# A recommender network on one core: a new order of steps, a single DRAM copy of the pair products, half as many scratch writes

## What was changed

- Order: in blocks 1 to 3 the layer-1 steps follow the transposes of their tiles, with layer 2 and 3 of the block before between them; 12 steps of layer 1 instead of 8 stand ahead of `gram`. Between `gram` and the first `pair` step stand four steps (block 0) or five (before: four or nine). The first transposes of the next block stand behind `h1`.
- The products are written to DRAM once (32 rows per partition, 1 MB a block); before, the first 16 rows were written a second time (0.5 MB). Pair rows are read for 31 partitions instead of 32; `gc` is zeroed once, and the weights of the pairs are put in rows to match.
- The scratch write stands behind every second gather.

```diff
+    def steps_with_previous(n):
+        yield ("tr", n, 1)
+        yield from emb(n, 0, 2)
+        yield from l2(n - 1, 0)
+        for m in range(2, KP):
+            yield ("tr", n, m)
+            yield from (l2(n - 1, m - 1) if m <= 4 else l3(n - 1, m - 5) if m < 7 else emb(n, 11, 12))
+            yield from emb(n, 2 * m - 2, 2 * m if m < KP - 2 else 2 * m - 1) if m < 7 else ()
...
-            for k in range(4):
-                yield from emb(n, k, k + 1)
-                yield ("tr", n, k + 2)
-                yield from l2(n - 1, k)
-            yield from emb(n, 4, 5)
-            yield ("tr", n, 6)
-            yield from emb(n, 5, 6)
-            yield ("tr", n, 7)
-            yield from l3(n - 1, 0)
-            yield from l3(n - 1, 1)
-            yield from emb(n, 6, 8)
+            yield from steps_with_previous(n)
         yield ("gram", n)
-        if n == 0:
-            yield from emb(n, 12, 13)
-        else:
-            yield from emb(n, 8, 11)
+        yield from emb(n, 12, 14)
         yield ("move", n)
         if n > 0:
             yield from l3(n - 1, 2)
-            yield from emb(n, 11, 14)
-        else:
-            yield from emb(n, 13, 14)
+        yield from emb(n, 14, 15)
         yield ("pairs", n)
-        yield from emb(n, 14, 16)
+        yield from emb(n, 15, 16)
...
-                    sp.dma_start(gd[:, 0:F, :], dg[:]).then_inc(s_gdw, 16)
-                    sp.dma_start(gd[:, F:GROW, :], dg[:, 0:F // 2, :]).then_inc(s_gdw, 16)
+                    sp.dma_start(gd, dg[:]).then_inc(s_gdw, 16)
...
-                                      ap=[[(GROW + 1) * QB, F], [F * GROW * QB, 4], [1, CROSS * QB]])
+                                      ap=[[(F + 1) * QB, F - 1], [F * F * QB, 4], [1, CROSS * QB]])
...
-                                gaps += 1
-                                nc.gpsimd.iota(gap[:], [[1, 96]], base=0,
-                                               channel_multiplier=0).then_inc(s_gap, 1)
-                                pool.wait_ge(s_gap, gaps)
+                            gaps += 1
+                            nc.gpsimd.iota(gap[:], [[1, 96]], base=0,
+                                           channel_multiplier=0).then_inc(s_gap, 1)
+                            pool.wait_ge(s_gap, gaps)
...
+            nc.vector.memset(gc[:], 0.0).then_inc(s_gczero, 1)
```

More of the change, by code:

```diff
@@ L15 @@
 CROSS = 4
-GROW = F + F // 2
 OT = 125
@@ L44, in l3 @@
         yield ("out", n, k)
+    def steps_with_previous(n):
[6 more added lines that the diff above has]
+            yield from emb(n, 2 * m - 2, 2 * m if m < KP - 2 else 2 * m - 1) if m < 7 else ()
     yield ("tr", 0, 0)
-    yield ("tr", 0, 1)
     for n in range(BLOCKS):
         if n == 0:
-            for m in range(2, KP - 1):
-                yield from emb(n, 2 * m - 4, 2 * m - 2)
+            for m in range(1, KP - 2):
+                yield from emb(n, 2 * m - 2, 2 * m)
                 yield ("tr", n, m)
+            yield ("tr", n, 6)
             yield from emb(n, 10, 11)
-            yield ("tr", n, KP - 1)
+            yield ("tr", n, 7)
             yield from emb(n, 11, 12)
         else:
-            for k in range(4):
-                yield from emb(n, k, k + 1)
-                yield ("tr", n, k + 2)
-                yield from l2(n - 1, k)
-            yield from emb(n, 4, 5)
-            yield ("tr", n, 6)
-            yield from emb(n, 5, 6)
-            yield ("tr", n, 7)
-            yield from l3(n - 1, 0)
-            yield from l3(n - 1, 1)
-            yield from emb(n, 6, 8)
+            yield from steps_with_previous(n)
         yield ("gram", n)
-        if n == 0:
-            yield from emb(n, 12, 13)
-        else:
-            yield from emb(n, 8, 11)
+        yield from emb(n, 12, 14)
         yield ("move", n)
@@ L75, in schedule @@
             yield from l3(n - 1, 2)
-            yield from emb(n, 11, 14)
-        else:
-            yield from emb(n, 13, 14)
+        yield from emb(n, 14, 15)
         yield ("pairs", n)
-        yield from emb(n, 14, 16)
+        yield from emb(n, 15, 16)
         yield ("pair", n, 0)
-        if n + 1 < BLOCKS:
-            yield ("tr", n + 1, 0)
         yield ("pair", n, 1)
         yield ("pair", n, 2)
-        if n + 1 < BLOCKS:
-            yield ("tr", n + 1, 1)
         yield ("pair", n, 3)
@@ L91, in schedule @@
             yield from l3(n - 1, 3)
+        if n + 1 < BLOCKS:
+            yield ("tr", n + 1, 0)
     for k in range(4):
@@ L111, in used_after, with grams_before @@
         return STEP[item] + 1
+    def grams_before(*item):
+        return sum(o[0] == "gram" for o in ITEMS[:ITEMS.index(item)])
     def outs_before(item):
         return sum(ITEMS.index(o) < ITEMS.index(item) for o in OUTS)
-    gd = nc.dram_tensor("gram_scratch", [4 * F, GROW, QB], fp32, kind="Internal").ap()
+    gd = nc.dram_tensor("gram_scratch", [4 * F, F, QB], fp32, kind="Internal").ap()
     ctx = ExitStack()
@@ L179, in recsys_kernel @@
         s_gc = sem("s_gc")
+        s_gczero = sem("s_gczero")
         s_gchi = sem("s_gchi")
@@ L252, in _ @@
                     sp.wait_ge(s_dgv, GROUPS * (n + 1))
-                    sp.dma_start(gd[:, 0:F, :], dg[:]).then_inc(s_gdw, 16)
-                    sp.dma_start(gd[:, F:GROW, :], dg[:, 0:F // 2, :]).then_inc(s_gdw, 16)
+                    sp.dma_start(gd, dg[:]).then_inc(s_gdw, 16)
                 if kind == "move":
-                    sp.wait_ge(s_gdw, 32 * (n + 1))
+                    sp.wait_ge(s_gdw, 16 * (n + 1))
                     if n > 0:
                         sp.wait_ge(s_gclo, n)
+                    else:
+                        sp.wait_ge(s_gczero, 1)
                     for kk in range(4):
                         src = bass.AP(tensor=gd.tensor, offset=(CROSS * kk + 1) * QB,
-                                      ap=[[(GROW + 1) * QB, F], [F * GROW * QB, 4], [1, CROSS * QB]])
-                        sp.dma_start(gc[F * kk:F * (kk + 1), :, :, :].rearrange("i c s q -> i c (s q)"),
+                                      ap=[[(F + 1) * QB, F - 1], [F * F * QB, 4], [1, CROSS * QB]])
+                        sp.dma_start(gc[F * kk:F * (kk + 1) - 1, :, :, :].rearrange("i c s q -> i c (s q)"),
                                      src).then_inc(s_gc, 16)
@@ L369, in _ @@
                     if n > 0:
-                        act.wait_ge(s_gdw, 32 * n)
+                        act.wait_ge(s_gdw, 16 * n)
                     gram_copies(n)
@@ L451, in _ @@
                     if n > 0:
-                        dve.wait_ge(s_gdw, 32 * n)
+                        dve.wait_ge(s_gdw, 16 * n)
                     gram_copies(n)
@@ L522, in layer2 @@
                         pe.wait_ge(s_sig, 4 * n)
-                    grams = GROUPS * (n + 1)
-                    pe.wait_ge(s_dga, grams)
-                    pe.wait_ge(s_dgv, grams)
+                    pe.wait_ge(s_dga, GROUPS * grams_before("l2", n, k))
+                    pe.wait_ge(s_dgv, GROUPS * grams_before("l2", n, k))
                 for c in range(4):
@@ L540, in layer3 @@
                     pe.wait_ge(s_sig, 4 * n + k - 1)
-                    if n + 1 < BLOCKS:
-                        pe.wait_ge(s_dga, GROUPS * (n + 2))
-                        pe.wait_ge(s_dgv, GROUPS * (n + 2))
+                    pe.wait_ge(s_dga, GROUPS * grams_before("l3", n, k))
+                    pe.wait_ge(s_dgv, GROUPS * grams_before("l3", n, k))
                 for c in range(H2 // P):
@@ L577, in pair_rows @@
             shift = CROSS * kk + t + 1
-            for i in range(F if shift < F // 2 else F // 2):
-                a, b = sorted(2 * (j % KT) + j // KT for j in (i, (i + shift) % F))
+            for i in range(F - 1):
+                at = (i, i + shift) if i + shift < F else (i + shift - F, i + 1)
+                a, b = sorted(2 * (j % KT) + j // KT for j in at)
                 rows[t, F * kk + i] = F * D + a * F - a * (a + 1) // 2 + b - a - 1
```

## What the kernel has to compute

```python
e = emb_tables[jnp.arange(F)[None, :], x]        # B, F, D = 1024, 32, 64; V = 1000
gram = jnp.einsum('bid,bjd->bij', e, e)
iu, ju = jnp.triu_indices(F, k=1)
cross = gram[:, iu, ju]                          # 496 per sample
h = jnp.concatenate([e.reshape(B, F * D), cross], axis=1)
h = jax.nn.relu(h @ W1 + b1)                     # 2544 -> 1024
h = jax.nn.relu(h @ W2 + b2)                     # 1024 -> 512
return jax.nn.sigmoid(h @ W3 + b3)               # 512 -> 1000
```

## The kernel as it stood

| | before |
|---|---|
| median of the runs | 560.76 us |
| profiled execution: time / span | 564.25 us / 562.5 us |
| busy: TensorE products / weight loads | 432.3 us (77%) / 400.4 us (71%) |
| busy: GpSimd / VectorE / ScalarE | 310.2 (55%) / 260.1 (46%) / 209.3 us (37%) |
| mean granted TensorE clock | 0.871 of full speed |
| HBM read / written | 69.22 MB / 10.39 MB |

### One profiled run, no edit

The page is one execution under the profiler, slowest core; times in us unless marked ns, Lnnn a source line. Parts: engine busy times, 40 slices in busy tenths (PEclk is TensorE's granted clock), DMA queues, the critical chain, the costliest instruction groups (busy, mean ns, idle before and its releaser), DMA issues.

```text
span 562.5 us, 9671 instructions
## 1 busy us (share of the span) xinstructions
PE 432.3 (77%) x3840; PEld 400.4 (71%) x3840; DVE 260.1 (46%) x630; ACT 209.3 (37%) x326; POOL 310.2 (55%) x517
## 2 busy tenths in 40 slices
PE   0067663544448699997659999999899999999896
PEld 0067663522226599995438889999899999899896
DVE  3134433200000369862103357877655978655650
ACT  3023222100001246551102345665544766544532
POOL 6887878778777788777777787786000000000000
PEclk9987789755556989998557999999999999999999
DMA  8233334111111865646115775667595565497422
GB/s 237 76 99 97 99 99 129 28 22 23 25 22 24 282 187 153 208 137 168 22 24 168 209 219 183 192 197 220 184 295 166 169 195 156 147 321 234 140 79 73
DMA packets 32606, 80.24 MB, mean 143 GB/s; under 512 B 6802, under 2 KB 13106, under 8 KB 32050
## 3 DMA queue, kind: packets, MB, share of 16 engines
q1 hardware_dynamic: 24370, 71.22, 40.0%
q0 software_dynamic: 8192, 8.40, 7.6%
HBM read 69.22 MB, written 10.39 MB: 142 GB/s over the span
## 4 chain that ended last, share of the span: by engine, by line
PE 67%; issue 16%; POOL 13%; DMA 1%; DVE 1%; ACT 1%; another core or an unknown queue 0%; ACTq 0%; DVEq 0%; POOLq 0%
PE h1p L467 13%; PE h1p L468 13%; PE h1p L469 13%; POOL emb L287 11%; PE misc L499 11%; PE misc L467 6%; PE misc L468 5%; PE misc L469 5%; POOL gap L293 3%; PE misc L482 2%; DMA emb<-tables_dram,idx 1%; DVE dg L413 0%; DMA xi<-x_dram 0%; ACT whi L310 0%
## 5 line engine op out<-in xcount | busy, mean ns | idle before, releaser
L287 POOL DMA_INDIRECT emb<-tables_dram,idx x256 | 252.5, 986 | 77.1 <-POOL gap L293 44.1
L396 DVE TENSOR_TENSOR wlo<-wraw,whi 128x256 fp32r<-128x256 f32 (+1 forms) x448 | 159.1, 420 | 74.3 <-ACT whi L310 58.9
L467 PE MATMUL h1p<-xhi,whi 128*128 128x256 f32 x512 | 153.1, 299 | 5.0 <-issue 3.0
L468 PE MATMUL h1p<-xlo,whi 128*128 128x256 f32 x512 | 151.2, 295 | 2.0 <-issue 1.1
L469 PE MATMUL h1p<-xhi,wlo 128*128 128x256 f32 x512 | 150.5, 294 | 2.7 <-issue 2.1
L310 ACT CAST whi<-wraw 128x1024 fp32r<-128x1024 f32 (+1 forms) x112 | 117.2, 1048 | 79.8 <-PE h1p L469 55.4
L467 PEld LDWEIGHTS h1p<-xhi,whi 128*128 128x128 f32 x512 | 103.8, 203 | 10.4 <-issue 9.3
L468 PEld LDWEIGHTS h1p<-xlo,whi 128*128 128x128 f32 x512 | 103.6, 202 | 5.2 <-issue 4.8
L499 PE MATMUL misc<-z 64*64 64x64 f32 x1024 | 62.1, 263 | 56.6 <-issue 54.9
L469 PEld LDWEIGHTS h1p<-xhi,wlo 128*128 128x128 f32 x512 | 103.1, 201 | 3.4 <-issue 2.8
L499 PEld LDWEIGHTS misc<-z 64*64 64x64 f32 x1024 | 42.1, 158 | 75.2 <-issue 72.7
(11 more groups left out here) (34 smaller groups left out, 528.5 us busy)
## 6 DMA issues: line engine op xcount, KB each, us to landing
wraw<-w_dram SPq DMA_DIRECT2D x96, 512.0 KB
wraw<-w_dram SPq DMA_DIRECT2D x16, 500.0 KB
emb<-tables_dram,idx POOLq DMA_INDIRECT x256
gram_scratch<-dg SPq DMA_DIRECT2D x4, 1024.0 KB
out_dram<-res SPq DMA_DIRECT2D x16, 250.0 KB
gram_scratch<-dg SPq DMA_DIRECT2D x4, 512.0 KB
gc<-gram_scratch SPq DMA_DIRECT2D x16, 128.0 KB
xi<-x_dram SPq DMA_DIRECT2D x1, 128.0 KB, 2.0
```

Source lines behind the costliest of these rows:

```text
L287: nc.gpsimd.indirect_dma_start(emb[:, n % 2, k, t, f * D:(f + 1) * D], None, tables, bass.IndirectOffsetOnAxis(ap=idx[:, BT * n + t, 2 * k ...
L396: last = nc.vector.tensor_tensor(wlo[:, u % RING, part], wraw[:, u % RAWS, part], whi[:, u % RING, part].bitcast(fp32), ALU.subtract)
L467: nc.tensor.matmul(dst, whi[:, slot, cols], hi, start=start, stop=False, skip_group_check=True)
L468: nc.tensor.matmul(dst, whi[:, slot, cols], lo, start=False, stop=False, skip_group_check=True)
```

## Expected

TensorE was taken to set the end, its first 190 us lost, until about 100 us following block 0's gathers. Sum: 561 - 11 (writes) - 9 (products) - 1 (single copy) + 3 (new waits) = 543 us, range 518 to 572.

## Measured

The edit cost 34.4% of the run time.

The kernel after takes 752.78 us (median of 10 runs, 750.18 to 756.87), the kernel before beside it 560.84 us: ratio 1.344, 95% interval 1.341 to 1.347, that is 192 us more. The profiled execution has a span of 756.1 us.

A forecast was written before the change was run, and what follows sets the result against it.

The forecast's parts named there:

- Bound: Whole kernel: TensorE sets the end, busy without break from 420 to 480 us; first 190 us lost to something else.
- Every second write dropped saves 0.11 to 0.25 us per gather, 7 to 16 us on the path: 64 gathers ahead of the first pair products: dropping every second scratch write saves 7 to 16 us, taken as 11.
- The products keep pace with the gathers, so a shorter round makes them faster: Block 0 pair products under gathers: some 75 us shrink by about an eighth with the gather round, 9 us saved.
- The strongest way to the other side: Block 0 pair products advance in pauses after scratch writes; first batch some 35 us longer, about 572 us; slower given 0.28.
- Five steps instead of nine between products and pair rows cost 3 us of new waits: Later blocks: only five steps, 14 us, between products and pair rows instead of nine; 3 us of new waits.
- Writing the products once saves a microsecond or two: First wait for pair rows: writing products once shortens it by a microsecond or two, entered as 1 us.

## Review

### Why the prediction was wrong

The forecast was 543 us, range 518 to 572; measured were 752.78 us. The main cause is the missing scratch writes: they paced the gathers, and with half of them gone TensorE, ScalarE and VectorE almost stand still for some 200 us while the gathers run. Putting the writes back alone took 101.4 us off the kernel after, and taking half of them out of the kernel before alone added 99.8 us. The second cause is the read of the pair rows in 31 partitions instead of 32, which runs at 24 GB/s: cutting each read into one of 16 and one of 15 partitions alone took 79.0 us off. Both edits together left 570.58 us, against 560.09 us for the kernel before.

- *Bound.* That TensorE sets the end from 420 us on and loses the first 190 us to the gathers was read rightly from the busy times. What the gathers do to the others was read too narrowly: as waiting for their data until about 100 us, and behind that as a slow pace of the pair products alone. The rows held the warning. The pair products of block 0 have all their data before they begin, and still 240 of them took 66 us under gathers, where all 256 took under 12 us without: gathers hold up work that does not need them.
- *Every second write dropped saves 0.11 to 0.25 us per gather, 7 to 16 us on the path.* This step failed. The saving is there at its low end, gathers start every 1.35 us instead of 1.45, but the write was priced as a cost on GpSimd alone. Its worth was what it left to the others: from 24 to 246 us TensorE did 48 us of work, three casts began 17, 67 and 30 us after the transposes that release them, and the first pair products were written 102.6 us later, not 20 us earlier.
- *The products keep pace with the gathers, so a shorter round makes them faster.* This was worth 9 us in the sum, and it was wrong in sign. (The stretch taken as 75 us was 68 us, 104.5 to 172.7.) Progress per gather is not fixed; it collapses when gathers come a little closer. On one chip, pairs of gathers at 1.53 us a gather gave 516.3 us and single gathers at 1.38 us gave 668.7 us.
- *The strongest way to the other side: products advance in the pause, some 35 us longer, about 572 us.* The right suspicion, sized at a third, and aimed at the pair products alone. The trouble reached the transposes and layer 1 too, and the pair products of block 0 only began at 254 us, where they then took 29 us. The number of pauses is not what counts: a kernel with one longer write behind each pair of gathers has half the pauses and took 516.3 us, where the kernel before took 518.1 us on the same chip. Later batches gave almost nothing back, 5.5 us in the kernel before with half of its writes.
- *Five steps instead of nine between products and pair rows cost 3 us of new waits.* As a price for the fewer steps it was about right: with the reads cut into 16 and 15 partitions TensorE waits 5.9 us in all for the pair rows, and 3.9 us with the writes behind every gather as well. What got no term in the sum is the read of 31 partitions, which stands in the diff. The wait was 80.7 us in four blocks, because the reads ran at 24 GB/s and a DMA share of 0.07, about that of one engine of 16.
- *Writing the products once saves a microsecond or two.* About so: in block 0 the first read follows the write's issue by 6.2 us before (182.2 to 188.4) and by 5.2 us after (284.8 to 290.0).

What stays open: by which path the gathers hold up the other engines. The records show late signals and missing issue, a DMA share of 0.20, and no wait on a named resource. Open is also whether the rate of the gathers counts or the share of time that GpSimd spends on the writes. And the last 10 us (ratio 1.017) belong to the order, to the single copy or to the eight reads; no run separated these.

### What to carry to other kernels

An instruction whose only effect is to slow an engine down may be pacing it for the others: before removing it, look at how the other engines fare while that engine runs, and change the spacing in small steps. A transfer's partition count is a performance number: going from 32 to 31 cost 79 us here, where writing half a megabyte less a block brought the first read forward by 1 us, and reads of 16 and 15 repaired it.

### What the runs showed of the hardware

- Gathers every 1.38 us (write of 8 elements, mean 0.149 us) against every 1.45 us (write of 96 elements, mean 0.226 us), the same program otherwise: 1.29 times the kernel before on one chip (668.70 against 518.06 us), 1.017 times on another (570.58 against 560.09 us). So a step of five per cent in spacing goes with a quarter of the run time; the two ratios are from different chips.
- In the four kernels with gathers every 1.35 to 1.38 us the first products were written at 281 to 285 us, in the four with 1.45 to 1.53 us at 132 to 182 us.
- A cast began 67 us behind the last record of the transposes that release it, while gathers started every 1.35 us; with gathers every 1.45 us no cast of the same block was more than 4.5 us late.
- Reads of 31 partitions also took longer to issue: the timeline shows 12.9 us on SyncE for four of them in block 3 after, against 1.8 us for four of 32 partitions in block 0 before:

```profile
679.22 12.90 SPq L259 DMA_DIRECT2D gc<-gram_scratch  x4
```

- The kernel before took 560.09 us on one chip (7 runs) and 518.06 us on another (one run), so times are compared only with runs on the same chip.
